# Four transformer-like layers on eight cores: the magnitude sums of the ternary weights moved from units 44 and 45 to units 28 and 29

## What was changed

VectorE takes the magnitudes and sums them in units 28 and 29 of its list, not in 44 and 45. TensorE's matmul over them stays in unit 46, and what reads its result stays in units 47 to 55.

```diff
                 if v == 30:
                     layer1_weights()
-                if v in (44, 45):
-                    ternary_sums(v - 44)
-                if v == 45:
+                if v in (28, 29):
+                    ternary_sums(v - 28)
+                if v == 29:
                     ternary_sums(2)
                 if v == 47:
                     ternary_scale()
```

## The computation

```python
def _quantize(W):
    gamma = jnp.mean(jnp.abs(W))
    return jnp.clip(jnp.round(W / (gamma + EPS)), -1.0, 1.0)

Wq1, Wq2 = _quantize(W1), _quantize(W2)            # 512x128 and 128x512
h = jax.nn.relu(jnp.einsum('bsd,fd->bsf', x, Wq1) + b1)
out = jnp.einsum('bsf,df->bsd', h, Wq2) + b2

# the whole: four steps, each with its residual and layer norm
x = _layernorm(x + linear_attention(x))            # running sums of exp(k) v
x = _layernorm(x + experts(x))                     # 16 experts, top 2, and a shared one
x = _layernorm(x + conv_scan_mlp(x))               # convolution, state scan, MLP
x = _layernorm(x + ternary_ffn(x))

# experts(x), computed for every expert and weighted by its gate (0 where not chosen):
for e in range(16):
    h = silu(x @ w1[e].T + b1[e]) * (x @ w3[e].T + b3[e])
    y = y + gate[:, e] * (h @ w2[e].T + b2[e])
```

## The kernel as it stood

| what | value |
|---|---|
| time, median of 3 runs | 495.34 us (495.3 to 495.68) |
| profiled execution | 495.91 us, span 493.7 us on the slowest core |
| spans of the 8 cores | 491.0 to 493.7 us |
| mean granted TensorE clock, 8 cores | 0.982 to 0.986 of full speed |
| TensorE busy | 461.5 us (93%) |
| VectorE busy | 389.1 us (79%) |
| GpSimd busy | 326.0 us (66%) |
| ScalarE busy | 251.0 us (51%) |

### Profiler output for the unedited kernel

One profiled execution on the slowest core, in us unless ns is written; L12 is line 12 of the kernel. 1 busy time (PEld: TensorE's weight loads), 2 busy tenths in 40 slices (PEclk: granted clock), 3 DMA queues, 4 the chain that ended last, 5 costly groups with the idle time before them and its releaser, 6 DMA issues.

```text
span 493.7 us, 6638 instructions; the slowest of 8 cores (491.0 to 493.7 us)
## 1 busy us (share of the span) xinstructions
PE 461.5 (93%) x1952; PEld 313.7 (64%) x1952; DVE 389.1 (79%) x625; ACT 251.0 (51%) x440; POOL 326.0 (66%) x317
## 2 busy tenths in 40 slices
PE   7898999999999898989999999988999979998896
PEld 5565555656565553567777867766775657776685
DVE  2789878888989899788987787777788886876343
ACT  1544443645444542175555665544545335468896
POOL 2799998989798989025767768683856636675000
PEclk9999999999999999989999999999999979999899
DMA  7730101101010000143233232221212112120001
GB/s 218 236 106 5 40 6 39 42 2 42 1 42 0 1 1 0 47 135 99 88 90 115 67 116 86 78 101 42 70 64 90 66 62 82 56 86 0 1 1 42
DMA packets 15638, 30.45 MB, mean 62 GB/s; under 512 B 3028, under 2 KB 4452, under 8 KB 15348
## 3 DMA queue, kind: packets, MB, share of 16 engines
q1 hardware_dynamic: 15044, 29.72, 18.9%
q10 hardware_dynamic: 432, 0.28, 0.3%
q0 software_dynamic: 128, 0.04, 0.1%
HBM read 29.21 MB, written 0.82 MB: 61 GB/s over the span
## 4 chain that ended last, share of the span: by engine, by line
PE 58%; DVE 21%; issue 8%; POOL 6%; ACT 5%; DMA 1%; DVEq 0%; POOLq 0%; ACTq 0%
PE bank L1265 9%; PE bank L1457 7%; PE bank L1459 6%; PE bank L1458 6%; PE bank L1294 4%; POOL h_lo L691 3%; PE bank L1187 3%; DVE work L2034 2%; DVE work L2041 2%; PE bank L1170 2%; DVE work L2139 2%; DVE prod_b L1779 2%; PE bank L1330 1%; PE bank L1291 1%; PE bank L1650 1%
## 5 line engine op out<-in xcount | busy, mean ns | idle before, releaser
L691 POOL TENSOR_TENSOR h_lo<-work,h_hi 128x512 fp32r<-128x512 f32 x81 | 106.3, 1315 | 92.2 <-ACT h_hi L943 82.3
L1030 ACT ACTIVATE bank<-bank,vec 128x512 f32<-128x512 f32 x72 | 47.2, 657 | 65.9 <-PE bank L1459 65.8
L1457 PE MATMUL bank<-t_hi,w_lo 128*128 128x512 f32 x162 | 71.6, 442 | 1.0 <-DVE work L2034 0.9
L1459 PE MATMUL bank<-t_hi,w_hi 128*128 128x512 f32 x162 | 65.9, 407 | 0.0
L943 ACT ACTIVATE h_hi<-work 128x512 fp32r<-128x512 f32 x81 | 50.7, 626 | 29.1 <-DVE work L2041 25.1
L1458 PE MATMUL bank<-t_lo,w_hi 128*128 128x512 f32 x162 | 65.4, 404 | 0.0
L593 POOL TENSOR_TENSOR x<-work 128x1024 f32<-128x1024 f32 x28 | 55.6, 1985 | 11.8 <-issue 10.8
L2041 DVE TENSOR_TENSOR work<-work,bank 128x512 f32<-128x512 f32 x72 | 49.5, 687 | 3.3 <-ACT bank L1030 0.8
L593 POOL TENSOR_TENSOR work<-work 128x1024 f32<-128x1024 f32 x21 | 40.6, 1950 | 6.0 <-ACT work L761 5.3
L1457 PEld LDWEIGHTS bank<-t_hi,w_lo 128*128 128x128 f32 x162 | 31.5, 195 | 12.9 <-DVE work L2034 2.9
L2034 DVE SCALAR_TENSOR_TENSOR work<-bank,vec,single_b 128x512 f32<-128x512 f32 x36 | 27.0, 749 | 16.0 <-PE bank L1459 11.9
(11 more groups left out here) (340 smaller groups left out, 1047.3 us busy)
## 6 DMA issues: line engine op xcount, KB each, us to landing
single_b<-gate_rows SPq DMA_DIRECT2D x72, 128.0 KB, 2.9
prod_b<-gate_rows SPq DMA_DIRECT2D x72, 128.0 KB, 2.9
xT<-in_keys_x SPq DMA_DIRECT2D x8, 512.0 KB, 3.7
x<-in_token_x SPq DMA_DIRECT2D x1, 1792.0 KB, 11.1
x<-in_w_moe SPq DMA_DIRECT2D x1, 1728.0 KB, 14.3
x<-in_token_x SPq DMA_DIRECT2D x1, 512.0 KB, 9.5
tern_w<-in_tern_w SPq DMA_DIRECT2D x1, 512.0 KB, 3.8
out<-work SPq DMA_DIRECT2D x4, 128.0 KB, 1.8
```

Source lines behind the costliest of these rows:

```text
L691: pl.tensor_tensor(h_lo[v % DEEP][:], hid[v % DEEP], h_hi[v % DEEP][:].bitcast(F32), ALU.subtract).then_inc(s("h_lo_done"), 1)
L1030: a.activation(gate_bank(v), gate_bank(v), ACT.Silu, bias=vcol("b1", u)).then_inc(s("silu_done"), 1)
L1457: mm(to, w_lo[:, blk, :], hi, start=start, stop=False)
L1459: return mm(to, w_hi[:, blk, :], hi, start=False, stop=stop)
```

## Expected

The prediction took VectorE to set the pace up to the sums, with TensorE waiting on it. It summed 495.34 - 3.9 + 0.5 = 491.9 us, put the likeliest time at 492.2 us for later waits, range 490.8 to 494.4.

## On the chip

New time over old: 0.997, so close to no change.

| what | before | after |
|---|---|---|
| time, median of 18 runs | 495.5 us | 494.05 us |
| ratio after to before, 95% interval | | 0.997 (0.9961 to 0.9979) |
| span of the profiled execution, slowest core | 493.7 us | 491.9 us |
| TensorE busy | 461.5 us | 460.5 us |
| VectorE busy | 389.1 us | 389.7 us |

In some runs the cores of a die show a lower granted clock and the time is some 20 us or more longer (528.82 us in one of the 18 of the kernel before), and the ratios leave such runs out.

A forecast was written before the change was run, and what follows sets the result against it.

The forecast's parts named there:

- The wait at the sums' matmul and the clock behind it: Unit 46: TensorE saves its 2.2 us wait for the sums and 1.7 us of lowered clock, together 3.9 us.
- The price in units 28 and 29: 2.63 us added there; 0.5 us charged for the layer-norm step behind unit 31, GpSimd's root not moved.
- What follows starts that much earlier: Behind unit 46: all that follows, tied by semaphores, should start 3.9 us earlier; later waits often take part.
- The rival: Units 32 to 33: TensorE waits, clock falls, costing 2.2 + 1.7 us; later wait swallows gain; 497 us; slower: chance 0.05.

## Afterwards

### Why the prediction was wrong on the size, and what the runs showed

**The main cause.** A gain of 4.0 us was made at the matmul over the sums, and a new wait at unit 53 took 2.2 us of it. With the 0.85 us paid earlier for the sums' new place and 0.3 us lost on the way to unit 53, 0.5 us were left in the trace where the experts' units end. TensorE came there 2.8 us earlier than in the kernel before, and VectorE could not follow: TensorE waited 2.3 us ahead of the side matmul x(1), on all 8 cores. On 2 cores the granted clock stayed at 1.00 behind the wait, and their lead went from 2.8 to 0.6 us by unit 54 and stayed there to unit 63, so the wait alone did this. On the other 6 the clock fell; on the slowest core it was 0.53 and 0.62 of full speed over 8 us, so 4 x 0.47 + 4 x 0.38 = 3.4 us of matmul time. That set units 54 and 55 back further, but five of the six had the same lead of 0.5 to 0.6 us at unit 56, and the slowest core at unit 64: the fall there left no lasting loss. With three VectorE operations moved from units 49 to 51 to units 72 to 74 in the changed kernel, the wait and the fall were gone, the lead held at 3.2 us to unit 74, and the time was 492.67 us, ratio 0.9943 (0.9929 to 0.9957) to the kernel before; without that move the ratio is 0.997 (0.9961 to 0.9979). The same move in the kernel before gave 1.0004 (0.9985 to 1.0023). By these ratios the change is worth 3.0 us with that place cleared, give or take 1.2, and 1.5 us without.

**The wait at the sums' matmul and the clock behind it.** The forecast said 2.2 + 1.7 = 3.9 us. Right: unit 48 came 3.97 us earlier, counted from unit 46. The wait is gone, and the clock is 1.00 where it had been 0.69 and 0.89. With the sums left where they were, and only the matmul over them and the reading of its result moved one unit later, unit 48 came 2.85 us earlier; the other 1.1 us came only with the work out of VectorE's list.

**The price in units 28 and 29.** The forecast charged 0.5 us, for a late layer-norm step on VectorE, and held that GpSimd's root was not moved since it had been begun earlier. The step was wrong and its size near: 0.86 us on all 8 cores, and through that root. One of its tiny operations, L671, took 1.05 us in place of 0.20, and ended at 290.31 us, when VectorE's new operation L1836 (289.01 to 290.25 us) had ended. With the sums left out it took 0.20 us and the delay was gone. The time with the sums left out, 494.09 us, was the same as with them in, so this price did not reach the measured time in a size that can be seen.

**"What follows starts that much earlier."** This is the step that failed. The forecast took the gain at one matmul as a gain of the whole kernel and allowed 0.3 us for later waits; the wait at x(1) alone took 2.2 us. VectorE was at work almost without a break from 352 us of the kernel before, and there was nothing to spare at x(1) even then: on all 8 cores it started 0.31 to 0.35 us after the end of VectorE's multiplication L2224, for which it waits, and it starts 0.31 to 0.32 us after it in the changed kernel too, where it plainly waits. The profile shows no idle time there before, because TensorE's last matmul had only just ended (362.52 + 0.40 = 362.92 us, and x(1) starts at 362.87). From VectorE's first expert operation of unit 49 to the start of L2224, the same list took 9.82 us before (352.04 to 361.86) and 12.44 us after (347.05 to 359.49). Four operations account for the 2.6 us: L1898 1.24 us for 0.23, L2052 1.81 for 0.69, L1900 0.67 for 0.41, L1897 0.71 for 0.48. TensorE itself came to its last matmul ahead of x(1) 0.24 us later, counted from the same operation (10.72 us for 10.48), and 2.62 - 0.24 = 2.4 us, of which the profile shows 2.3 as idle. The measured 494.05 us still lies in the stated range, up to 494.4 us, but the wait that put it near the edge was not among those worked out.

**Why the same operations took longer.** In the trace, GpSimd's L691 runs from 349.05 to 350.34 us and VectorE's L1898 ends at 350.42; L691 runs again from 357.07 to 358.36 us and L2052, started at 357.10, ends 0.55 us later, at 358.91. In the kernel before, GpSimd's operation had ended at 353.86 us, before L1898 started at 353.94, and L2052 was the first to start, at 360.59, with GpSimd's own operation stretched to 1.71 us. L1898 took 1.24 to 1.25 us on all 8 cores after and 0.22 to 0.23 us on all 8 before. In the Trainium skill, "SBUF — State Buffer", section "Who interferes with whom", the two engines share a pair of ports, a VectorE instruction with both inputs in SBUF contends over it with a GpSimd instruction that reads SBUF, and it is the order of issue that decides which of the two is blocked. L1898, L2052 and L1836 are such operations, and the trace agrees in all three places. No run took this overlap away with the list kept as it is, so that the overlap stretched them is argued from the times of start and end; what the runs show is that a list without the three moved operations, L2052 among them, removes the wait, although L1898 still takes 1.24 us. L1897 and L1900 look alike: they end 0.06 and 0.07 us after a GpSimd operation that was running when they started (L657, to 349.09 us, and L691, to 354.22 us).

**The rival.** The strongest way to the slow side put the new wait at units 32 to 33, with 497 us. The price in the new place was 0.86 us and no fall of the clock. It was the other half of that sentence that came, the later wait that swallows gain, and it took a good part of the gain and not more than it.

**What stays open.** The experts' units account for 0.5 us of the measured 1.5: that is the lead that is left at unit 80, the last, which starts at 446 us of the kernel before (the experts run beyond the 430 us given ahead). From there to the end the median core took 47.2 us before and 45.9 after. The difference goes with a stretch of half clock at 454 to 463 us, which 5 of 8 cores had before and 1 of 8 after; but with the three operations moved 6 or 7 of 8 cores had it, with the sums' move and without. Whether the change has a part in that, no run shows. Between units 63 and 66 the cores of the changed kernel part, from 1.4 us ahead to 0.6 us behind, with stretches of half clock at 393 to 408 us; what sets these is not shown either, nor why two cores kept their clock through the 2.3 us wait. The start of unit 8 (234.85 us before and 233.95 after, median of the cores) says nothing of the change: the kernel before with only the three operations moved, which is the same up to there, has 233.69.

### What to carry to other kernels

A wait taken off the pacing engine is worth its full length only as far as the next engine has slack. So before summing a gain, look a few steps on for operations that start as soon as another engine's result is there. The list of waits does not show them: x(1) had no idle time before it, and yet it started just the 0.3 us after VectorE's result that it needs when it does wait. Here three operations, 1.7 us by themselves, had to leave VectorE's list in the right place before the lead of 3.1 us could be kept to unit 74. Where a clock fall follows a wait, a moved wait can move the fall too (here on 6 of 8 cores), and a fall can cost less in the end than the matmul time that it takes: five of the six cores had made it up two units later. Lists that run beside each other meet at other points once one of them shifts, and durations read from the old trace may then not hold.

### What the runs showed of the hardware that was not expected

- A VectorE operation on 128x64 elements took 1.24 us in place of 0.23, and a GpSimd operation on 128x8 elements 1.05 us in place of 0.20, each ending just after the other engine's operation that it had met.
- Waits of TensorE of 2.2 to 3.0 us in the middle of full work were followed by a granted clock of 0.5 for some microseconds, but not every time: behind the same 2.3 us wait, the clock fell on 6 cores and stayed at 1.00 on 2.
- A small side product in a shared bank can cost more by where it is read than by its length: read one unit later, it held TensorE for 3.03 us and the kernel took 497.81 us, against 495.67 for the kernel before.
